# Row masks by tile, and half of the loads ahead moved, in the third edge stage of a graph network

**Profile.** One profiled execution on the slowest core, in us unless ns is written; L12 is line 12 of the kernel. 1 busy time (PEld: TensorE's weight loads), 2 busy tenths in 40 slices (PEclk: granted clock), 3 DMA queues, 4 the chain that ended last, 5 costly groups with the idle time before them and its releaser, 6 DMA issues. The chain is left out here.

```text
span 2758.8 us, 39278 instructions
## 1 busy us (share of the span) xinstructions
PE 2385.2 (86%) x13379; PEld 2039.4 (74%) x13379; DVE 1580.9 (57%) x3064; ACT 1078.2 (39%) x1858; POOL 828.8 (30%) x683
## 2 busy tenths in 40 slices
PE   7889999999999899999999879957776359999476
PEld 7878898989989789999999768855232247777364
DVE  6733232332323566666666544486999567778554
ACT  2234333333433333333333356633665353333332
POOL 1001010101000111111111054345998345665566
PEclk9999999999999899999999989979888679999787
DMA  6101010101001333333333144332565674775444
GB/s 214 48 9 58 19 57 19 57 16 43 27 15 69 114 112 114 111 105 106 121 128 121 67 132 122 92 142 102 203 221 181 202 252 178 264 258 215 147 152 134
DMA packets 117374, 327.38 MB, mean 119 GB/s; under 512 B 24701, under 2 KB 38141, under 8 KB 99243
## 3 DMA queue, kind: packets, MB, share of 16 engines
q1 hardware_dynamic: 73666, 229.26, 23.1%
q0 software_dynamic: 42336, 97.19, 11.8%
q10 hardware_dynamic: 1296, 0.01, 0.0%
HBM read 244.82 MB, written 128.49 MB: 135 GB/s over the span
## 5 line engine op out<-in xcount | busy, mean ns | idle before, releaser
L137 PE MATMUL b_y_ps<-W23h,b_Rh 128*128 128x320 f32 x800 | 249.2, 311 | 0.0
L138 PE MATMUL b_y_ps<-W23l,b_Rh 128*128 128x320 f32 x800 | 246.0, 308 | 0.0
L139 PE MATMUL b_y_ps<-W23h,b_Rl 128*128 128x320 f32 x800 | 246.0, 308 | 0.0
L1055 POOL DMA_INDIRECT c_G<-T,c_idx x80 | 83.5, 1044 | 451.6 <-DVE c_U L1152 429.2
L137 PE MATMUL b_hid_ps<-b_hTh,W1h 128*128 128x512 f32 x500 | 200.0, 400 | 7.9 <-ACT b_Rh L668 7.9
L137 PE MATMUL c_u_ps<-W1h,c_hTh 128*128 128x320 f32 x640 | 201.2, 314 | 1.0 <-DVE c_U L1152 1.0
L138 PE MATMUL b_hid_ps<-b_hTl,W1h 128*128 128x512 f32 x500 | 198.8, 398 | 0.0
L139 PE MATMUL b_hid_ps<-b_hTh,W1l 128*128 128x512 f32 x500 | 198.7, 397 | 0.0
L138 PE MATMUL c_u_ps<-W1l,c_hTh 128*128 128x320 f32 x640 | 197.7, 309 | 0.0
L139 PE MATMUL c_u_ps<-W1h,c_hTl 128*128 128x320 f32 x640 | 197.7, 309 | 0.0
L766 DVE TENSOR_TENSOR b_Rl<-b_R,b_Rh 128x512 fp32r<-128x512 f32 x100 | 69.2, 692 | 224.1 <-ACT b_Rh L668 224.1
(11 more groups left out here) (417 smaller groups left out, 6955.7 us busy)
## 6 DMA issues: line engine op xcount, KB each, us to landing
b_X<-in_x SPq DMA_DIRECT2D x21, 1024.0 KB, 5.1
x<-n_O SPq DMA_DIRECT2D x20, 1032.0 KB, 4.9
g_X<-x SPq DMA_DIRECT2D x20, 1032.0 KB, 7.0
x<-c_XB SPq DMA_DIRECT2D x20, 1028.0 KB, 4.8
n_X<-x SPq DMA_DIRECT2D x20, 1028.0 KB, 7.5
x<-g_O SPq DMA_DIRECT2D x20, 1024.0 KB, 3.9
c_XB<-in_x SPq DMA_DIRECT2D x19, 1024.0 KB, 5.3
out<-g_B SPq DMA_DIRECT2D x19, 1024.0 KB, 4.8
```

The source lines that it names most:

```text
L137: pe.matmul(out, ah, bh, start=first, stop=False)
L138: pe.matmul(out, ah, bl, start=False, stop=False)
L139: return pe.matmul(out, al, bh, start=False, stop=last)
L1055: pool.indirect_dma_start(G[:, i // GROUP, i % GROUP, :], None, T0[:, :], bass.IndirectOffsetOnAxis(idx[:, i:i + 1], 0), bounds_check=ROWS ...
```

**Starting point.**

| What | us |
|---|---|
| Median of 3 runs | 2761.21 (2760.06 to 2762.33) |
| Span of the profiled execution | 2758.8 |
| First gather issue of the edge stage, from the span's start | 2164.47 |
| Last sum of the edge stage copied to T (start) | 2258.54 |
| First gather issue of the node stage | 2263.71 |
| Four loads of x2 ahead, issued | 2213.57, 2220.96, 2229.48, 2238.56 |
| Their size, and the median from issue to landing of all 20 loads of x2 groups | 1032 KB each, 7.0 |

**Computes.**

```python
def _L2_gnn_ref(x, edge_index, W, b):
    n = x.shape[0]
    loops = jnp.arange(n, dtype=edge_index.dtype)
    row = jnp.concatenate([edge_index[0], loops])
    col = jnp.concatenate([edge_index[1], loops])
    deg = jax.ops.segment_sum(jnp.ones(row.shape[0], dtype=x.dtype), row, num_segments=n)
    dis = jax.lax.rsqrt(deg)
    norm = dis[row] * dis[col]
    h = x @ W.T + b
    out = jax.ops.segment_sum(norm[:, None] * h[row], col, num_segments=n)
    return jax.nn.relu(out)
...
h = jnp.maximum(_layernorm(x, axis=-1), 0.0)
x = x + _L2_gnn_ref(h, edge_index, L2_gnn_W, L2_gnn_b)
```

**Change tried.** Row 0 of a tile is masked alone, as soon as that tile has landed: tiles 0 to 2 at the start, then tile t+3 ahead of the work on tile t; ScalarE waits for its own tile's mask. The edge stage loads two groups of x2 for the node stage instead of four, and the node stage issues the loads of groups 2 and 3 itself, as SP's first work there.

```diff
+AHEAD = 2
...
-        RX = ahead["X"].shape[1]
...
-                    elif t % GROUP == 0 and 0 < t // GROUP - 3 <= RX:
+                    elif t % GROUP == 0 and 0 < t // GROUP - 3 <= AHEAD:
                         g = t // GROUP - 4
                         sp.dma_start(ahead["X"][:, g, :, :], group_rows(x2, g, XW)).then_inc(next_loaded, 16)
...
-                sp.wait_ge(next_loaded, 16 * RX)
+                sp.wait_ge(next_loaded, 16 * AHEAD)
...
                 def norm_row(t):
-                    act.wait_ge(masked, t // GROUP + 1)
+                    act.wait_ge(masked, t + 1)
...
-                def mask(g):
-
-                    for j in range(GROUP):
-                        dve.wait_ge(x_loaded[j], 16 * (g + 1))
-                    own = X[0:1, GROUP * g:GROUP * g + GROUP, F:XW]
-                    dve.tensor_scalar(own, own, 0.0, None, ALU.mult).then_inc(masked, 1)
+                def mask(t):
+
+                    dve.wait_ge(x_loaded[t % GROUP], 16 * (t // GROUP + 1))
+                    dve.tensor_scalar(X[0:1, t, F:XW], X[0:1, t, F:XW], 0.0, None, ALU.mult).then_inc(masked, 1)
...
-                mask(0)
+                for t in range(3):
+                    mask(t)
                 split(0)
                 split(1)
                 for t in range(ET):
-                    if t % GROUP == 0 and t + GROUP < ET:
-                        mask(t // GROUP + 1)
+                    if t + 3 < ET:
+                        mask(t + 3)
...
-                for u in range(RING):
+                for u in range(AHEAD):
                     sp.sem_inc(x_loaded[u], 16)
+                for u in range(AHEAD, RING):
+                    load(0, u)
                 groups(sp, body)
```

**Predicted.** Transfers were taken to bound the third edge stage; gains of 5, 2.5 and 2 us less 1 us for masks end it 8.5 us sooner. Less 1 us in the node stage, that is -7.5 us: 2753.7 us, range 2746 to 2760 us.

**After the run.** Run time went up by 1.1%.

The changed kernel took 2789.65 us (2788.58 to 2793.31) against 2760.64 us (2759.15 to 2762.33) for the kernel before on the same chip: a ratio of 1.0107, 95% interval 1.0092 to 1.0121, some 29 us or 1.1% slower. The profiled execution has a span of 2791.6 us, against 2758.8 us.

A forecast was written before the change was run, and what follows sets the result against it.

The forecast's parts named there:

- transfers set the pace of the edge stage: Third edge stage, 2190 to 2240 us: DMA share 1.03 to 1.05 at 362 to 384 GB/s; VectorE work waits behind transfers.
- 1 us for all extra masks: Edge stage tail: nine or so extra masks of at most 0.16 us each fall there, costing 1 us.
- taking two loads of x2 out of the full stretch: Edge stage: two x2 groups of 1.06 MB each leave the saturated stretch, 5.5 to 5.8 us, counted as 5 us gained.
- 1 us in the node stage: Node stage: two loads run beside the first T2 gathers; first-group delay up to 2.65 us is hidden, 1 us lost.
- the first stores start 2.5 us sooner: Edge stage start: first mask no longer waits for four tiles, so ScalarE, first sums and stores start some 2.5 us sooner.
- VectorE would trail the last gathers by fewer tiles: Edge stage end: with less lead demanded, VectorE trails by fewer than twelve tiles at about 1.3 us each; 2 us gained.
- The rival named for a slower kernel: Edge stage's end barely moves and both loads, 5.8 us, land on node stage's first gathers: about 2764 us; slower given 0.06.

**Why the prediction was wrong.**

The forecast was some 7.5 us faster, 2753.7 us; the kernel became 29 us slower. The main cause is a ring of waits that the masks by tile closed. VectorE issues in program order: mask of tile t+3, remainder of tile t+2, copy of the sums of tile t, then the mask of tile t+4. ScalarE normalizes tile t+3 ahead of its rounded copy of tile t+2, and for that it needs the mask of tile t+3; VectorE's remainder of tile t+2 needs this copy, and the mask of tile t+4 stands behind it. So the two engines take turns. Here are VectorE and ScalarE for one tile of the changed kernel, in order of time; the brackets give the idle time before an instruction and what ended it:

```profile
2248.16 0.15 DVE L2059 TENSOR_SCALAR f_X<-f_X 1x4 f32<-1x4 f32 x1
...
2248.34 0.81 ACT L2040 ACTIVATE f_X<-f_X 128x512 f32<-128x512 f32 x1 [1.43 <-DVE f_X L2059]
...
2249.06 0.61 ACT L2050 CAST f_Yh<-f_X 128x516 fp32r<-128x516 f32 x1
...
2249.70 0.70 DVE L2063 TENSOR_TENSOR f_Yl<-f_X,f_Yh 128x516 fp32r<-128x516 f32 x1 [1.39 <-ACT f_Yh L2050]
...
2250.31 0.69 DVE L2070 COPY f_T<-f_s_ps 128x516 f32<-128x516 f32 x1
2250.92 0.15 DVE L2059 TENSOR_SCALAR f_X<-f_X 1x4 f32<-1x4 f32 x1
```

From mask to mask it is 0.18 + 0.72 + 0.64 + 0.61 + 0.61 = 2.76 us, counted from start to start, and neither wait is for a transfer. VectorE so waited for ScalarE at 37 tiles, 52.0 us in all, against 4.1 us before. From the first copy of sums to the last it took 110.7 us, against 77.7 before; 39 steps of 2.76 us are 107.6. The edge stage grew from 94.1 to 125.0 us. With one tile more of lead for the masks, and nothing else, the kernel took 2760.0 us, 0.9987 of the 2763.22 us that the kernel before took on the chip of these runs; with ScalarE alone reordered, so that its copy no longer stood behind the later normalization, 2760.7 us. Either way cuts the ring, and the loss is gone; so the ring is the cause, and not the number of masks.

The Trainium skill, "Trainium Architecture — The Big Picture", section "What this means for kernel authors", says that the engines are independent and that work on one does not block another's unless a semaphore stands between them. The trace agrees for this ring: the two waits of 1.43 and 1.39 us in one period are semaphore waits of one engine on the other.

Point by point:

- That transfers set the pace of the edge stage: right for the kernel before until the fill of G (DMA share 1.03 to 1.05 in its full stretches; the twelve tiles behind the fill went mostly at VectorE's own 1.2 us), and no longer true of the changed one, where the share fell to 0.23 behind the gathers. The step that failed is the one after it: the forecast priced a mask only as its 0.16 us on VectorE and the landing that it waits for, 1 us for all extra masks, and took a smaller lead as pure gain. What it did not follow is who waits for the mask, and that the next mask itself waits for that engine: in place of the 1 us, nearly every tile took 2.76 us. The masks of four tiles at once came one to four tiles of VectorE's work ahead of the place where ScalarE's chain needs them; a lead of three tiles, with ScalarE two tiles ahead in its own order, leaves none.
- That taking two loads of x2 out of the full stretch is worth 5 us, less 1 us in the node stage: the sum fits, but the traces do not show it where it was put. With the loads moved and the masks left by group the kernel took 2759.5 us against 2763.22 us, by the ratio 3.9 us faster (1.1 to 6.4). In the one profiled execution of each, the edge stage took 93.3 us against 94.1, a gain of 0.8 us and not of 5, and these two executions show no gain over all (spans of 2759.5 and 2758.8 us); where the 3.9 us are gained stays open. The waits for the first two gathered groups of the node stage add up to 10.6 us with and without the moved loads, so the 1 us of loss was not seen there either.
- That the first stores start 2.5 us sooner: seen, with no gain that shows in the whole. The first copy to T came 14.9 us after the first gather before, 12.0 us in the changed kernel and 11.2 us with one tile more of lead. Yet that last kernel, moved loads included, was at 0.9987, no better than the moved loads alone at 0.9986. Its last gather was issued 75.1 us after the first, against 73.5 us there, and the median gather took 6.9 us to land instead of 6.0. That earlier stores take from the gathers what they gain is the likely reading; no run isolated it. It also fits the changed kernel, where the stores came late and the gathers were all issued 68.8 us after the first, 68.5 us with the masks by tile and all four loads left in place.
- That VectorE would trail the last gathers by fewer tiles: the reverse, 19 tiles were left after the fill of G instead of 12. With the ring cut the direction was right: 10 tiles were left with one tile more of lead, 9 with ScalarE reordered, yet in both the last gather was issued later, and the edge stage took 94.3 and 94.5 us.
- The rival named for a slower kernel, loads that land on the node stage's first gathers, is not what happened: with the masks by tile and all four loads left in the edge stage the kernel took 2791.5 us against 2763.22 us, the whole loss.

**What to carry to other kernels.**

When a wait is made finer, follow the awaited instruction around: who waits for it, what stands behind that on the other engine, and whether the next of its kind stands behind this: if the ring closes within one tile, the period is the sum of its members however little each engine is busy. A repeated gap of the same length on both engines, each ended by the other, was the sign of it (1.43 and 1.39 us, at nearly every tile), and one tile more of lead for the masks, or a reordering of ScalarE, removed it. The Trainium skill, "Perfetto Trace Analysis", section "Optimization Strategy", says that consistent bubbles on the engine that should be saturated can mean too few buffers; here the buffers were enough, as the run with one tile more of lead shows, and the lead was short.

**What the runs showed of the hardware.**

TensorE's granted clock was 0.50, the lower of its two levels, 1.2 GHz, in all stretches of the changed kernel from 2190 to 2290 us but one; in the tail TensorE stood still for 0.70 us at every tile, waiting for VectorE. Before, the clock was 0.73 to 0.84 from 2175 to 2240 us and 1.00 from 2250 to 2260 us. TensorE was not in the ring, and its clock cost little: VectorE's last waits for TensorE at the stage's end were 0.17, 1.02 and 1.66 us, against 0.29 and 0.77 us before.

The fill of G on GpSimd does not stop every VectorE instruction. Here is the changed kernel while the fill runs, POOL, ScalarE and VectorE in order of time:

```profile
2239.25 3.52 POOL L2034 MEMSET g_G<- 128x4112 f32 x1 [2.14 <-DVE g_const L2088]
...
2239.92 0.70 DVE L2063 TENSOR_TENSOR f_Yl<-f_X,f_Yh 128x516 fp32r<-128x516 f32 x1 [0.80 <-ACT f_Yh L2050]
2240.53 0.69 DVE L2070 COPY f_T<-f_s_ps 128x516 f32<-128x516 f32 x1
2241.14 1.65 DVE L2059 TENSOR_SCALAR f_X<-f_X 1x4 f32<-1x4 f32 x1
...
2242.83 0.81 ACT L2040 ACTIVATE f_X<-f_X 128x512 f32<-128x512 f32 x1 [2.94 <-DVE f_X L2059]
```

The remainder, with two SBUF inputs, and the copy out of PSUM kept their 0.70 and 0.69 us inside the fill; the small mask, 0.15 us at most other tiles, took until the fill's end at 2242.8 us. The Trainium skill, "SBUF — State Buffer", section "Who interferes with whom", has it so: `tensor_scalar` can take the port pair that VectorE shares with GpSimd, and an instruction with two SBUF inputs contends only with a GpSimd instruction that reads SBUF. The trace agrees with both, since the fill only writes.

In the kernel before a mask stood still for 4.28 us, with the remainder behind it for 4.20 us; POOL and VectorE in order of time:

```profile
2237.81 0.99 POOL L2030 DMA_INDIRECT f_X<-x,src  x1 [1.19 <-DMA f_X<-x,src]
2238.09 4.28 DVE L2061 TENSOR_SCALAR f_X<-f_X 1x16 f32<-1x16 f32 x1
...
2238.79 3.56 POOL L2034 MEMSET g_G<- 128x4112 f32 x1
```

That mask began 0.70 us before the fill, while POOL was issuing the last gather, and ended with the fill at 2242.4 us, so the fill alone does not account for its whole time. What stands behind such a mask on VectorE waits with it: with one tile more of lead, a copy out of PSUM behind a mask of 4.14 us took 3.35 us, and both ended with the fill.
